# A small constant as a 17th column of a sum, and layer norm statistics by aggregate operations

## What was changed

The sum over a head's 16 features now runs over 17 columns, of which the last holds the constant; it is set once at the start, and the tile `compare` is laid out in rows of 17, for the router's comparisons too. The layer norm statistics of each sub-tile go through `bn_aggr`, which gives mean and variance; one operation then adds the small constant, and for the first norm one more negates the mean. These raise the semaphore that GpSimd waits for, in the first norm once each, and VectorE no longer waits for it itself.

```diff
--- before.py
+++ after.py
@@ -296,16 +296,16 @@
 
 
         stats = sb("stats", [P, SUBS, 6])
-        m_sum, m_dif, v_sum = (sb(n, [P, SUBS]) for n in ("m_sum", "m_dif", "v_sum"))
+        mv1, mv2 = (sb(n, [P, SUBS, 2]) for n in ("mv1", "mv2"))
         minus_mean, veps1, rstd1, shift1 = (sb(n, [P, SUBS]) for n in ("minus_mean", "veps1", "rstd1", "shift1"))
-        mean, veps2, rstd2 = (sb(n, [P, SUBS]) for n in ("mean", "veps2", "rstd2"))
-        compare = sb("compare", [P, SUBS * 2 * E * E])
+        veps2, rstd2 = (sb(n, [P, SUBS]) for n in ("veps2", "rstd2"))
+        compare = sb("compare", [P, S // DH, DH + 1])
 
         def compared(n):
-            return compare[:, 0:SUBS * n * 2 * n].rearrange("p (s a t b) -> p s a t b", s=SUBS, a=n, t=2)
-
-
-        block_t = compare[:, 0:S]
+            return compare[:, 0:SUBS * n, 0:2 * n].rearrange("p (s a) (t b) -> p s a t b", s=SUBS, t=2)
+
+
+        block_t = compare[:, :, 0:DH]
         e_cmp, g_cmp = compared(E), compared(GROUPS)
 
         logit = sb("logit", [P, SUBS, RG])
@@ -368,7 +368,7 @@
         tanh_done, TANH = sem("tanh_done"), nth("ACT", ("gate",))
         h_hi_done, H_HI = sem("h_hi_done"), nth("ACT", ("split",))
 
-        var1_ready, VAR1 = sem("var1_ready"), nth("DVE", ("ln1_stats",))
+        var1_ready, VAR1 = sem("var1_ready"), nth("DVE", ("ln1_stats",), 2)
         var2_ready, VAR2 = sem("var2_ready"), nth("DVE", ("ln2_stats",))
         norm2_ready, NORM2 = sem("norm2_ready"), nth("DVE", ("ln2_apply",))
         state_done, STATE = sem("state_done"), nth("DVE", ("state",))
@@ -756,19 +756,16 @@
                 ins.then_inc(chain, 1)
                 dve.wait_ge(chain, own[0])
 
-            def layernorm_stats(src, veps, loaded=None, value=0):
+            def layernorm_stats(src, mv, veps, ready, loaded=None, value=0):
                 for s in range(SUBS):
                     if loaded is not None and s == HALF:
                         dve.wait_ge(loaded, value)
                     last = nc.vector.bn_stats(stats[:, s, :], src[:, s, :])
                 link(last)
-                m0, m1, v0, v1 = (stats[:, :, j] for j in (1, 4, 2, 5))
-                nc.vector.tensor_tensor(m_sum[:, :], m0, m1, ALU.add)
-                nc.vector.tensor_tensor(m_dif[:, :], m0, m1, ALU.subtract)
-                link(nc.vector.tensor_tensor(v_sum[:, :], v0, v1, ALU.add))
-                nc.vector.scalar_tensor_tensor(m_dif[:, :], m_dif[:, :], 0.25, m_dif[:, :], ALU.mult, ALU.mult)
-                link(nc.vector.tensor_scalar(v_sum[:, :], v_sum[:, :], 1.0 / D, LN_EPS, ALU.mult, ALU.add))
-                link(nc.vector.tensor_tensor(veps[:, :], m_dif[:, :], v_sum[:, :], ALU.add))
+                for j in range(SUBS):
+                    last = nc.vector.bn_aggr(mv[:, j, :], stats[:, j, :])
+                link(last)
+                nc.vector.tensor_scalar(veps[:, :], mv[:, :, 1], LN_EPS, None, ALU.add).then_inc(ready, 1)
 
             def beaten(values, n, cmp, before, rank):
                 other = values.unsqueeze(2).broadcast_to([P, SUBS, n, n])
@@ -780,6 +777,7 @@
                 link(nc.vector.tensor_reduce(rank[:, :, :], cmp[:, :, :, :, :].rearrange("p s a t b -> p (s a) (t b)"),
                                              AX.X, ALU.add))
 
+            link(nc.vector.memset(compare[:, :, DH:DH + 1], ATT_EPS))
             for name, i, b in program("DVE"):
                 if name == "piece":
                     _, cols, hi, lo = PIECES[i]
@@ -789,14 +787,13 @@
                 elif name == "ln1_stats":
                     if b == 0:
                         dve.wait_ge(x_half, 16)
-                        layernorm_stats(x_in[0], veps1, x_loaded[0], 16)
+                        layernorm_stats(x_in[0], mv1, veps1, var1_ready, x_loaded[0], 16)
                     else:
                         dve.wait_ge(x_loaded[b % XB], 16 * (b // XB + 1))
                         wait(dve, shift_ready, SHIFT, "rstd1", 0, b - 1)
-                        layernorm_stats(x_in[b % XB], veps1)
-                    nc.vector.tensor_scalar(minus_mean[:, :], m_sum[:, :], -0.5, None, ALU.mult)\
+                        layernorm_stats(x_in[b % XB], mv1, veps1, var1_ready)
+                    nc.vector.tensor_scalar(minus_mean[:, :], mv1[:, :, 0], -1.0, None, ALU.mult)\
                         .then_inc(var1_ready, 1)
-                    dve.wait_ge(var1_ready, VAR1["ln1_stats", 0, b])
                 elif name == "ln1_apply":
 
                     dve.wait_ge(shift_ready, SHIFT["rstd1", 0, b])
@@ -878,9 +875,8 @@
                 elif name == "den":
                     dve.wait_ge(qk_done, QK["qk", i, b])
                     wait(dve, rden_wide, WIDE, "wide", i, b - 1)
-                    link(nc.vector.transpose(block_t, cum[:, i, :]))
-                    link(nc.vector.tensor_reduce(den[:, :], block_t.rearrange("p (a d) -> p a d", d=DH), AX.X, ALU.add))
-                    link(nc.vector.tensor_scalar(den[:, :], den[:, :], ATT_EPS, None, ALU.add))
+                    link(nc.vector.transpose(block_t, cum[:, i, :].rearrange("p (a d) -> p a d", d=DH)))
+                    link(nc.vector.tensor_reduce(den[:, :], compare[:, :, :], AX.X, ALU.add))
                     nc.vector.reciprocal(rden[:, i, :], den[:, :]).then_inc(rden_done, 1)
                     dve.wait_ge(rden_done, RDEN["den", i, b])
                 elif name == "spread":
@@ -921,15 +917,13 @@
                     dve.wait_ge(drained[BANK["wo", 1]], USES["wo", 1, b])
                     wait(dve, rstd2_ready, RSTD2, "rstd2", 0, b - 1)
                     wait(dve, norm2_ready, NORM2, "ln2_apply", 0, b - 1)
-                    layernorm_stats(x_mid[b % 2], veps2)
-                    nc.vector.tensor_scalar(mean[:, :], m_sum[:, :], 0.5, None, ALU.mult).then_inc(var2_ready, 1)
-                    dve.wait_ge(var2_ready, VAR2["ln2_stats", 0, b])
+                    layernorm_stats(x_mid[b % 2], mv2, veps2, var2_ready)
                 elif name == "ln2_apply":
                     dve.wait_ge(rstd2_ready, RSTD2["rstd2", 0, b])
                     wait_at(dve, 0, b)
                     wait_at(dve, 1, b)
                     for s in range(SUBS):
-                        last = nc.vector.tensor_scalar(norm2[:, s, :], x_mid[b % 2][:, s, :], mean[:, s:s + 1],
+                        last = nc.vector.tensor_scalar(norm2[:, s, :], x_mid[b % 2][:, s, :], mv2[:, s, 0:1],
                                                        rstd2[:, s:s + 1], ALU.subtract, ALU.mult)
                     last.then_inc(norm2_ready, 1)
                 elif name == "router":
```

## What the kernel has to compute

```python
def _layernorm(x, axis=-1, eps=1e-05):
    m = jnp.mean(x, axis=axis, keepdims=True)
    v = jnp.var(x, axis=axis, keepdims=True)
    return (x - m) / jnp.sqrt(v + eps)

# attention: 16 heads of 16; EPS = 1e-8; q, k = elu(proj) + 1
def step(carry, qkv):
    kv_sum, k_sum = carry
    q_i, k_i, v_i = qkv
    kv_sum = kv_sum + jnp.einsum('bhd,bhe->bhde', k_i, v_i)
    k_sum = k_sum + k_i
    num = jnp.einsum('bhd,bhde->bhe', q_i, kv_sum)
    den = jnp.sum(q_i * k_sum, axis=-1, keepdims=True)
    out_i = num / (den + EPS)
    return ((kv_sum, k_sum), out_i)

x = x + _L0_attn_ref(_layernorm(x), Wq, Wk, Wv, Wo)
x = x + _L0_ffn_ref(_layernorm(x), ...)   # 8 routed experts, top 4, and a shared one
```

## Baseline

| | before |
|---|---|
| median of three runs | 1035.05 us |
| the profiled execution's own time: its span | 1032.8 us |
| TensorE matmul busy | 1007.5 us (98%) |
| VectorE busy | 870.3 us (84%), 1855 instructions |
| ScalarE busy | 422.9 us (41%) |
| GpSimd busy | 537.7 us (52%) |
| chain that ended last, TensorE | 86% |
| chain that ended last, VectorE | 5% |

### Its profile

The page is one execution under the profiler, slowest core; times in us unless marked ns, Lnnn a source line. Parts: engine busy times, 40 slices in busy tenths (PEclk is TensorE's granted clock), DMA queues, the critical chain, the costliest instruction groups (busy, mean ns, idle before and its releaser), DMA issues.

```text
span 1032.8 us, 22213 instructions
## 1 busy us (share of the span) xinstructions
PE 1007.5 (98%) x8437; PEld 858.1 (83%) x8437; DVE 870.3 (84%) x1855; ACT 422.9 (41%) x750; POOL 537.7 (52%) x440
## 2 busy tenths in 40 slices
PE   6889999999999999999999999999999999999997
PEld 5667888888888888888888888888888888888886
DVE  5988989898988889889898998889889798877564
ACT  5755343434434244343434434344343434422222
POOL 5763545646454564445546444564545546343653
PEclk9999999999999999999999999999999999999999
DMA  5011425335252543425335252543424335241411
GB/s 204 2 47 43 105 60 136 81 103 113 58 138 63 147 89 103 97 64 136 75 103 113 59 141 65 147 83 103 102 64 136 71 105 114 58 116 42 124 61 64
DMA packets 235162, 96.49 MB, mean 93 GB/s; under 512 B 161713, under 2 KB 217521, under 8 KB 235057
## 3 DMA queue, kind: packets, MB, share of 16 engines
q1 hardware_dynamic: 235056, 95.07, 36.0%
HBM read 66.60 MB, written 28.44 MB: 92 GB/s over the span
## 4 chain that ended last, share of the span: by engine, by line
PE 86%; DVE 5%; DMA 4%; ACT 2%; POOL 1%; issue 1%; SPq 1%; DVEq 0%; ACTq 0%; POOLq 0%
PE bank L1003 54%; PE y_bank L1003 18%; PE bank L1112 6%; PE bank L1128 4%; PE bank L1099 2%; PE bank L1142 1%; DMA x_dram<-blocks 1%; DMA expo<-x_dram 1%; POOL xa_lo L720 1%; DMA cw_all<-in_w_qkvo 1%; DVE et L971 1%; PE bank L1154 1%; SPq L555 0%; DMA cw_all<-cw_dram 0%; DVE blocks L847 0%
## 5 line engine op out<-in xcount | busy, mean ns | idle before, releaser
L1003 PE MATMUL bank<-xt_hi,wg_hi 128*128 128x512 f32 x576 | 237.2, 412 | 3.1 <-DVE et L971 2.4
L1003 PE MATMUL bank<-xt_hi,wg_lo 128*128 128x512 f32 x576 | 228.0, 396 | 0.0
L1003 PE MATMUL bank<-xt_lo,wg_hi 128*128 128x512 f32 x576 | 227.8, 395 | 0.0
L746 POOL TENSOR_TENSOR h_lo<-et,h_hi 128x512 fp32r<-128x512 f32 x142 | 181.0, 1291 | 89.4 <-ACT h_hi L696 89.1
L743 POOL TENSOR_TENSOR et<-et,cw_all 128x512 f32<-128x512 f32 x124 | 163.5, 1338 | 111.9 <-DVE et L977 93.7
L874 DVE TENSOR_TENSOR scores<-bank,cst 128x512 f32<-128x512 f32 x240 | 152.7, 682 | 35.3 <-PE bank L1112 29.0
L1003 PE MATMUL y_bank<-wd_hi,h_hi 128*128 128x256 f32 x576 | 164.9, 286 | 0.2 <-POOL h_lo L746 0.2
L1003 PE MATMUL y_bank<-wd_lo,h_hi 128*128 128x256 f32 x576 | 162.0, 281 | 0.0
L1003 PE MATMUL y_bank<-wd_hi,h_lo 128*128 128x256 f32 x576 | 161.4, 280 | 0.0
L1003 PEld LDWEIGHTS bank<-xt_hi,wg_hi 128*128 128x128 f32 x576 | 108.3, 188 | 41.7 <-issue 16.9
L696 ACT ACTIVATE h_hi<-et 128x512 fp32r<-128x512 f32 x144 | 86.1, 624 | 117.1 <-POOL et L743 60.2
(11 more groups left out here) (136 smaller groups left out, 1871.5 us busy)
## 6 DMA issues: line engine op xcount, KB each, us to landing
cw_all<-cw_dram SPq DMA_DIRECT2D x124, 256.0 KB, 3.9
x_dram<-blocks SPq DMA_DIRECT2D x112, 128.0 KB, 3.4
out_y<-x_mid SPq DMA_DIRECT2D x32, 256.0 KB, 4.6
x_in<-in_x SPq DMA_DIRECT2D x15, 512.0 KB, 5.3
num_t<-x_dram SPq DMA_DIRECT2D x15, 512.0 KB, 4.1
expo<-x_dram SPq DMA_DIRECT2D x13, 512.0 KB, 4.0
k_dram<-blocks SPq DMA_DIRECT2D x52, 96.0 KB, 2.6
k_tok<-k_dram SPq DMA_DIRECT2D x13, 384.0 KB, 3.4
```

What stands on the lines that cost most here:

```text
L746: nc.gpsimd.tensor_tensor(h_lo[:, i % HR, :], et[:, i % ET, :], h_hi[:, i % HR, :].bitcast(f32), ALU.subtract).then_inc(h_lo_done, 1)
L1003: ins = nc.tensor.matmul(dst, l, r, start=first and n == 0, stop=last and n == 2, skip_group_check=shared)
```

## Timing with the edit

The kernel needs nearly the same time, 0.39% less.

The changed kernel takes 1031.78 us (median of 6 runs, 1030.35 to 1032.75) where the kernel before takes 1035.37 us beside it. The ratio is 0.9961, with a 95% interval of 0.9947 to 0.9975, or 4.0 us (0.0039 x 1035.4). The profiled execution took 1031.95 us, its span 1030.2 us; VectorE's busy time fell from 870.3 to 838.3 us, TensorE's stayed (1007.5 and 1007.4 us).

What follows compares the result with a forecast made beforehand. TensorE was taken to bound the middle, leaving gains in the fill: 3.9 us of additions less 0.15 us plus 0.6 us for norms, 4.3 us, of which 2.6 us reach the end, giving 1032.4 us, range 1029.8 to 1034.9 us.

Steps and rivals of the forecast that it cites:

- Four additions on the chain of the fill, 3.9 us: Fill, den step: four additions of the small constant, 0.80, 1.28, 1.22 and 0.62 us, lie on the path setting the end.
- the 4.3 us taken off VectorE's chain with the norms: Fill: 3.9 us of additions, less 0.15 us for four longer reductions, plus some 0.6 us from norms.
- a good half, 2.6 us, at the end: Fill: of 4.3 us, 2.6 us reach the end; TensorE idles only 7.4 us from 30 to 90 us.
- The longer reduction, about 40 ns: Den step: 32 more elements in the reduction add about 40 ns to its 687 ns; four give back 0.15 us.
- Three or four norms in the fill at 0.2 us each, 0.6 us off the chain: Layer norms in the fill: 0.2 us gained for each, some 0.6 us in all, off VectorE's chain.
- The work that it takes from VectorE there is slack: Middle: TensorE busy without a gap from 300 to 400 us, VectorE 87 of 100 us, so VectorE savings there are slack.
- Slower through aggregates of 0.5 us each or slow transposes: Fill: aggregates of some 0.5 us or transposes slowed by rows 17 apart delay VectorE's evictions, 1038 us; chance of slower 0.07.

## Looking back

### Why the prediction was right in its number, and wrong on the middle

**The main cause.** The change took 4.0 us off, where 2.6 us had been forecast, all of it in the fill: the forecast for the fill came out, and 1.4 us more came from where it had put nothing. The range, 5.2 to 0.1 us off, was wide enough for both. The largest part that is shown is in the fill, the first 87 us: with the small constant in the sum, as its 17th column, VectorE no longer makes an addition of its own in the den step. TensorE gains 2.56 us there in the changed kernel (2.57 in a second trace). In three more kernels that have the column in the fill it gains 2.48, 2.48 and 2.53 us; in five executions without it, of four edited kernels and of the kernel before, it gains at most 0.09 us. The remaining 1.5 us fit the aggregates behind the fill: an estimate over 164 timed runs of nine kernels gives them 1.9 us, with an error of 0.6 us, beside 2.6 us (0.5) for the column.

**Four additions on the chain of the fill, 3.9 us, and of the 4.3 us taken off VectorE's chain with the norms a good half, 2.6 us, at the end: right.** The fill gave 2.56 us. The cost was waiting inside the instruction: the 32 additions took 181 to 1318 ns, and each that took more than 183 ns ended 36 to 43 ns after the end of a GpSimd operation. The reduction and the reciprocal beside them, at most 722 and 356 ns, took no such wait. The Trainium skill, page "SBUF — State Buffer", section "Who interferes with whom", says that a tensor_scalar can contend with GpSimd for a pair of ports that one of them holds for a whole instruction, and that a tensor_reduce never does on trn2; the traces agree, as the wait vanished when the constant moved into the reduction. That a good half would reach the end was a guess. Behind the first two additions (0.80 and 1.28 us) TensorE was 1.7 us ahead, and behind the last two (1.22 and 0.62 us) only 0.8 us more.

**The longer reduction, about 40 ns: right.** It was 33 ns.

**Three or four norms in the fill at 0.2 us each, 0.6 us off the chain: the size and the path were wrong.** From the end of the statistics to GpSimd's power an undelayed norm is 0.3 to 0.4 us shorter, but none stood on the chain of waits there, and with the aggregates alone TensorE gained 0.09 us by 87 us.

**"The work that it takes from VectorE there is slack", from 87 us on: this step failed.** It took one stretch without a gap, 300 to 400 us, for the whole middle. In the kernel before TensorE does wait elsewhere, first of all at the two projections with which the attention of the fourth batch begins. The matmul before the first of them starts at 141.26 us, and matmuls of this kind follow each other every 0.23 us (timeline, start us, us):

```profile
141.26 0.40 PE L1003 MATMUL bank<-xt_hi,wg_lo 128*128 128x512 f32 x1
142.09 0.47 PE L1003 MATMUL bank<-xa_hi,wa_hi 128*128 128x512 f32 x1 [0.43 <-POOL xa_lo L720]
```

The same two with the aggregates alone:

```profile
140.96 0.39 PE L997 MATMUL bank<-xt_hi,wg_lo 128*128 128x512 f32 x1
141.19 0.40 PE L997 MATMUL bank<-xa_hi,wa_hi 128*128 128x512 f32 x1
```

Before, the projection is 0.60 us late, for it waits until GpSimd has split the turned input; with the aggregates it follows at once. Its delay and that of the second projection, near 150 us, make 0.60, 1.88, 1.91, 1.45, 0.64 and 0.67 us in the six traces that have the old norms behind the first list of steps (batches 0 to 2), and 0, 0, 0, 0 and 0.50 us in the five that have the aggregates there: 1.1 us less in the mean. In the chain of waits of the kernel before (start us, us, what):

```profile
134.16 4.01 DMA expo<-x_dram
...
139.42 2.54 POOL xa_lo L720 x2
141.96 0.14 issue
142.09 5.86 PE bank L1003 x24
```

The projections of later batches are late by 1.1 to 2.9 us in all with either form of the norms, so no gain shows there. The turned input begins with the layer norm's statistics. One norm in the middle, before (timeline, start us, us):

```profile
366.18 1.39 DVE L763 BATCH_NORM_STATS2 stats<-x_in 128x6 f32<-128x256 f32 x4
367.60 0.92 DVE L766 TENSOR_TENSOR m_sum<-stats 128x4 f32<-128x4 f32 x1
...
369.18 0.17 DVE L797 TENSOR_SCALAR minus_mean<-m_sum 128x4 f32<-128x4 f32 x1
369.43 1.01 POOL L713 TENSOR_TENSOR rstd<-veps,power 128x4 f32<-128x4 f32 x1 [0.93 <-DVE minus_mean L797]
```

and after:

```profile
362.81 1.38 DVE L763 BATCH_NORM_STATS2 stats<-x_in 128x6 f32<-128x256 f32 x4
364.23 0.38 DVE L766 BATCH_NORM_AGGREGATE mv<-stats 128x2 f32<-128x6 f32 x4
364.65 0.58 DVE L768 TENSOR_SCALAR veps<-mv 128x4 f32<-128x4 f32 x1
365.14 0.15 DVE L795 TENSOR_SCALAR minus_mean<-mv 128x4 f32<-128x4 f32 x1
365.37 1.01 POOL L713 TENSOR_TENSOR rstd<-veps,power 128x4 f32<-128x4 f32 x1 [0.18 <-DVE minus_mean L795]
```

From the end of the statistics to GpSimd's power it is 1.86 us before (369.43 - 366.18 - 1.39) and 1.18 us after. The medians over the batches are 1.86 and 1.17 us, and 1.11 and 0.70 us in the second norm. That this shortening is what makes the projections near 141 and 150 us punctual is argued from these rows; no run isolates it.

**Slower through aggregates of 0.5 us each or slow transposes: did not come.** An aggregate is 157 ns, four take 0.38 us, and the transposes kept their 700 ns.

**What hid the parts.** New tiles shift those behind them, and the pace of TensorE's down steps, the second product of each expert, goes by that. With the column alone they took 1340 instead of 1324 ns, (1339.9 - 1323.6) x 144 = 2.3 us more, and that kernel took 1035.02 against 1036.0 us although its fill was 2.48 us shorter. With the aggregates alone the kernel took 1032.67 against 1036.0 us, of which up to 2.0 us are the places. With an unused tile of 32 bytes and no instruction changed they took 1293 ns, and the kernel was faster (0.9984, 0.9970 to 0.9999). In the changed kernel they took 1322 ns, so at most 0.3 us of the measured 4.0 us are owed to it.

**What stays open.** How much of the fill's 2.5 us is kept to the end isn't settled by the times of single kernels: the kernel with the column alone and the one with the column in the first list of steps alone read 0.9989 and 0.9994, each with a costly place of the tiles, and only the estimate over all runs gives 2.6 us. With both parts of the change made in the first list of steps alone (batches 0 to 2), and undone behind it, the kernel took 1029.76 us, 6.4 us less than before ((1 - 0.9938) x 1036) and faster than all else. Its down steps (1304 ns) are worth up to 2.8 us and its fill 2.5; the rest goes with the clock, as four of its six runs had a mean granted clock of 1.000, which 19 of 74 runs of before had, and at that clock it is 5.2 us faster. Of what the aggregates are worth, 1.1 us is seen at two projections; the rest of the estimate's 1.9 us, with its error of 0.6, is not located. Which tile's place TensorE minds, and why, wasn't tried.

### What to carry to other kernels

A small VectorE operation can cost a GpSimd operation's length instead of its own; look at the spread of its durations, not at its size, and fold it into an instruction that doesn't wait, first where the fill of the pipeline is serial. One stretch of 100 us in which TensorE is busy without a gap doesn't speak for the rest of the middle: compare the starts of the same matmul in two traces, and look where the distance between them jumps. And before the parts of a change are priced by undoing them, keep every tile at its address, as 32 bytes of padding were worth nearly as much here as either part, and compare runs at the same granted clock.

### What was not expected of the hardware

- Where the tiles lie changes the pace of matmuls by up to 4%: 12 matmuls of the down step took 1293 to 1341 ns in nine kernels, and the same to 0.3 ns in two executions of one kernel.
- Executions of one kernel part at single events. In the second execution of before the router's comparisons met GpSimd's split of the turned input (start us, us; the first line is GpSimd's):

```profile
138.81 2.54 POOL L720 TENSOR_TENSOR xa_lo<-expo,xa_hi 128x512 fp32r<-128x512 f32 x2 [0.18 <-ACT xa_hi L620]
```

```profile
138.93 1.27 DVE L776 TENSOR_TENSOR compare<-g_sum 128x64 f32<-128x64 f32 x1
140.12 1.31 DVE L777 TENSOR_TENSOR compare<-g_sum 128x64 f32<-128x64 f32 x1
```

  In the first execution they took 0.22 us each, GpSimd coming 0.6 us later; TensorE lost 1.13 us at the projection near 150 us.
- In the changed kernel TensorE stands idle for 2.35 us up to 1007.97 us, behind a transfer, and its granted clock falls from 1.00, the level of 2.4 GHz, to a mean of 0.87 and then 0.79 in the two stretches around and behind; from 1009 to 1012 us it is 0.50, the level of 1.2 GHz:

```profile
1005.00:1010.00 5.00, 2.65 (x9) 1.83 (x8) 1.97 (x3) 2.31 (x4) 4.64 (x4) 0.87 0.18 68
1010.00:1015.00 5.00, 5.00 (x23) 4.16 (x23) 1.26 (x2) 1.23 (x2) 2.66 (x3) 0.79 0.00 0
```

  The clock falls so in four of the eleven traces, behind idle times of 2.32, 2.35, 2.48 and 3.13 us: in both of the changed kernel, in the second of before, and in that with both parts of the change made in the first list of steps alone. In the other seven it stays at 1.00 there, behind idle times of 2.01 to 2.50 us. It goes by the execution and not by the change: a mean clock of 0.998 or less stands in 47 of 74 runs of before and in 12 of 18 of the changed kernel. From 1006 us to the end the four took 1.4 to 2.2 us more than before's first trace, the other six at most 0.2 us more. The four have a mean clock of 0.998 and the seven 0.999 or 1.000, and the runs of before differ likewise: 1036.36 us in the median at 0.998, 1034.49 us at 1.000.
